# Expert outputs scattered to one row per token and choice, and summed into X on the chip

**Profiler page.** How to read it: one execution, slowest core, us unless ns; L and a number is a source line. 1 busy time by engine, 2 the same in 40 slices (tenths; PEclk the granted TensorE clock), 3 DMA queues, 4 the chain that set the end, 5 groups by cost and what they waited for, 6 DMA issues and landing times.

```text
span 1234.9 us, 16836 instructions
## 1 busy us (share of the span) xinstructions
PE 1011.0 (82%) x5262; PEld 653.1 (53%) x5262; DVE 826.9 (67%) x1922; ACT 492.9 (40%) x963; POOL 454.4 (37%) x396
## 2 busy tenths in 40 slices
PE   3669863586777699999999999999999952998991
PEld 1356553244654455555556555555765631676761
DVE  7769997888958677777777777777756872232310
ACT  3879965653457422222222222222232310545450
POOL 6768883435623420000000000000005673577776
PEclk9889986798998699999999999999998975999996
DMA  2486771000002400000810000000001324556532
GB/s 80 150 275 230 238 238 37 0 1 1 1 2 81 158 18 18 17 25 17 338 39 1 18 26 17 23 19 1 18 18 48 108 95 123 109 89 132 88 36 23
DMA packets 66450, 91.29 MB, mean 74 GB/s; under 512 B 10191, under 2 KB 44337, under 8 KB 65873
## 3 DMA queue, kind: packets, MB, share of 16 engines
q1 hardware_dynamic: 52593, 81.77, 20.8%
q0 software_dynamic: 13504, 8.62, 4.9%
q10 hardware_dynamic: 288, 0.10, 0.0%
HBM read 46.51 MB, written 44.80 MB: 74 GB/s over the span
## 4 chain that ended last, share of the span: by engine, by line
PE 52%; DVE 14%; issue 12%; POOL 10%; ACT 6%; DMA 4%; SPq 2%; POOLq 0%; ACTq 0%; DVEq 0%
PE banks L1697 44%; POOL out_dram L1169 3%; POOL expert_in_scratch L1131 3%; PE banks L1732 2%; DMA out_dram<-arena 2%; POOL arena L1028 1%; DVE arena L742 1%; DVE banks L735 1%; POOL arena L1017 1%; DMA band_scratch<-arena 1%; DMA arena<-band_scratch 1%; SPq L775 1%; DVE q_small L703 1%; SPq L815 1%; PE banks L1537 1%
## 5 line engine op out<-in xcount | busy, mean ns | idle before, releaser
L1697 PE MATMUL banks<-arena 128*128 128x128 f32 (+3 forms) x1480 | 379.4, 395 | 10.5 <-ACT arena L1493 9.3
L1697 PEld LDWEIGHTS banks<-arena 128*128 128x128 f32 (+1 forms) x1480 | 201.9, 190 | 84.6 <-issue 63.1
L1169 POOL DMA_INDIRECT out_dram<-arena x80 | 126.1, 1577 | 70.4 <-issue 40.4
L1422 ACT ACTIVATE arena<-banks 128x512 f32<-128x512 f32 x64 | 38.2, 597 | 174.1 <-PE banks L1732 174.1
L1127 POOL IOTA arena<- 128x32 f32 x1 | 0.2, 215 | 251.8 <-DVE ttt_proj_wT L2264 251.8
L1697 PEld LDWEIGHTS banks<-ttt_proj_w,arena 128*128 128x128 f32 x512 | 67.8, 194 | 31.7 <-issue 29.2
L1537 PE MATMUL banks<-arena 128*32 128x64 f32 (+1 forms) x1024 | 63.4, 227 | 20.3 <-DVE arena L2011 20.3
L2203 DVE TENSOR_TENSOR arena<-arena,banks 128x512 f32<-128x512 f32 x64 | 44.0, 688 | 51.5 <-PE banks L1697 51.4
L1125 POOL TENSOR_TENSOR router_x<-router_x,router_b 128x256 f32<-128x256 f32 x1 | 0.7, 728 | 205.3 <-ACT router_b L1447 205.3
L1537 PEld LDWEIGHTS banks<-arena 128*32 128x32 f32 x1024 | 60.8, 116 | 28.5 <-DVE arena L2011 25.8
L1131 POOL DMA_INDIRECT expert_in_scratch<-arena,put_at x64 | 63.0, 984 | 28.8 <-issue 25.3
(11 more groups left out here) (348 smaller groups left out, 2130.9 us busy)
## 6 DMA issues: line engine op xcount, KB each, us to landing
band_scratch<-arena SPq DMA_DIRECT2D x32, 512.0 KB, 3.9
arena<-band_scratch SPq DMA_DIRECT2D x128, 128.0 KB, 3.0
arena<-expert_in_scratch SPq DMA_DIRECT2D x14, 589.5 KB
expert_in_scratch<-arena SPq DMA_DIRECT2D x4, 1244.5 KB
expert_in_scratch<-arena SPq DMA_DIRECT2D x5, 982.5 KB
arena<-kT_scratch SPq DMA_DIRECT2D x16, 256.0 KB, 2.7
arena<-k_scratch SPq DMA_DIRECT2D x16, 256.0 KB, 2.6
arena<-in_L_ffn_W_dram SPq DMA_DIRECT2D x16, 256.0 KB
```

The costliest lines, as they stand in the source:

```text
L1169: pool.indirect_dma_start(out=out_rows_dram, out_offset=bass.IndirectOffsetOnAxis(ap=y_at[0:r, s, j:j + 1], axis=0), in_=yo[0:r, q, j % 4, ...
L1422: nc.scalar.activation(hT[:, q, :], bank[2][:], ACT.Copy).then_inc(tt["hT"].sem, tt["hT"].unit)
L1697: return nc.tensor.matmul(out_, lhsT, rhs, start=start, stop=stop)
```

**Old kernel.**

- time, median of 3: 1233.82 us (1231.97 to 1236.74)
- profiled execution: 1236.68 us, its span 1234.9 us
- TensorE busy: 1011.0 us (82%)
- VectorE busy: 826.9 us (67%)
- ScalarE busy: 492.9 us (40%)
- GpSimd busy: 454.4 us (37%)
- DMA bytes: 91.29 MB
- granted TensorE clock, mean: 0.928

**Task.**

```python
gate_vals, exp_idx = jax.lax.top_k(probs, K)                 # K = 2, E = 8
capacity = int(np.ceil(CF * T * K / E))                      # T = 4096: 1229
pos = jnp.sum((jnp.cumsum(oh, axis=0) - oh) * oh, axis=-1)
keep = pos < capacity
buf = buf.at[eidx, pos_c].add(jnp.where(keep[:, None], xk, 0.0))
h = jax.nn.gelu(jnp.einsum('ecd,edf->ecf', buf, W1) + b1[:, None, :], approximate=True)
ye = jnp.einsum('ecf,efd->ecd', h, W2) + b2[:, None, :]
gathered = ye[eidx, pos_c] * (gv * keep.astype(gv.dtype))[:, None]
out = jnp.sum(gathered.reshape(K, T, Dx), axis=0)
...
x = x + _L1_ffn_ref(_layernorm(x, axis=-1), ...)
```

**Change tried.** Scatters no longer add. For the first seven experts a tile's rows go to `choice_rows_scratch`, at row (choice x 4096 + token); for the eighth to `last_rows_scratch`, at row token. Both are cleared with zeros by twelve stores, issued after the loads of the second step of the test-time training. GpSimd no longer waits for earlier scatters or for the store of X. When the seventh expert's rows have landed, SyncE loads both choices in four quarters; VectorE adds them to X, the first two quarters inside the last expert. When the eighth's rows have landed they are loaded and added in quarters, and each quarter of X is stored.

```diff
--- before.py
+++ after.py
@@ -438,7 +438,15 @@
         powers = sb("powers", P, 3, 2 * TPB)
         put_at = sb("put_at", P, NA, dt=U32)
         buf_dram = nc.dram_tensor("expert_in_scratch", (ROWS, RW), F32, kind="Internal").ap()
-        out_rows_dram = out.rearrange("b t d -> (b t) d")
+        choice_dram = nc.dram_tensor("choice_rows_scratch", (TOPK * T, D), F32, kind="Internal").ap()
+        last_dram = nc.dram_tensor("last_rows_scratch", (T, D), F32, kind="Internal").ap()
+        ZY = 8
+        N_CLEARED = (TOPK + 1) * T // (P * ZY)
+        cleared = k_saved[0].again(NB // 2)
+        choice_in = [k_load[0].again(NB * STEPS), k_load[1].again(NB * STEPS), q_load[0].again(NB // 2), q_load[1].again(NB // 2)]
+        last_in = [band_saved[0].again(NB), band_saved[1].again(NB), band_saved[2].again(NB), k_saved[1].again(NB // 2)]
+        choice_added = ns["grad"].again(3 * STEPS)
+        last_added = ns["sq"].again(3 * STEPS)
 
         rt = {"raw": xT5_mm.again(NB), "lx": xT5_ready.again(NB), "logits": res_ready.again(NB), "apart": logits_shifted,
               "gated": e_exp.again(NB * NG + NT), "step": fp4_step.again(9 + 4 * 2 * NB), "prefix_mm": wqT_mm.again(2),
@@ -469,6 +477,8 @@
         yo = view(o10, 3, TPB, D)
         o10 += 3 * TPB * D
         assert o10 <= 17000, o10
+        choice_rows = view(17000, TOPK, NB, TPB * D)
+        last_rows = view(17000 + TOPK * NB * TPB * D, NB, TPB * D)
         b1_n = sb("b1_n", NE * FCH, P)
         b1_T = sb("b1_T", P, NE * FCH)
         b1_s = sb("b1_s", P, 2, FCH)
@@ -870,6 +880,10 @@
                     sp.dma_start(buf_dram[ROWS - rest:, :], fill[0:rest, 0, :]).then_inc(filled.sem, filled.unit)
                     assert rest <= P and n_filled + 1 == N_FILLED
 
+            for dram, rows in ((choice_dram, TOPK * T), (last_dram, T)):
+                for r0 in range(0, rows, P * ZY):
+                    sp.dma_start(dram[r0:r0 + P * ZY, :].rearrange("(p r) d -> p (r d)", r=ZY), zeros[:, 0:ZY * D]).then_inc(cleared.sem, cleared.unit)
+
             sp.wait_ge(tt["gV"].sem, tt["gV"].at(STEPS * NT))
 
             def load_q(g, s):
@@ -879,11 +893,9 @@
             o_v = out.rearrange("b (p c) d -> p b (c d)", c=TPB)
 
             def store_x(q):
-                sp.wait_ge(x3_ready.sem, x3_ready.at((q + 1) * NB // NQ))
+                sp.wait_ge(last_added.sem, last_added.at(q + 1))
                 sl = slice(q * NB // NQ, (q + 1) * NB // NQ)
                 sp.dma_start(o_v[:, sl, :], XB[:, sl, :]).then_inc(stored.sem, stored.unit)
-            for q in range(NQ - 1):
-                store_x(q)
             sp.wait_ge(f_hr.sem, f_hr.at(NB * HC))
             sp.wait_ge(f_o.sem, f_o.at(NB))
 
@@ -907,7 +919,6 @@
 
             load_w(0, 0)
             load_w(1, 1)
-            store_x(NQ - 1)
             sp.wait_ge(scattered.sem, scattered.at(NA))
             for q, (c0, c1) in enumerate(PIECES):
                 for k, dst in ((0, bn_l), (1, b2_l)):
@@ -922,8 +933,22 @@
                     load_rows(2 * i + s + 2, s)
                     load_w(2 * i + s + 2, s)
 
+            def rows_of(dram, first, q):
+                return dram[first:first + T, :].rearrange("(b p c) d -> p b (c d)", p=P, c=TPB)[:, q * NB // NQ:(q + 1) * NB // NQ, :]
+
+            for q in range(3):
+                sp.wait_ge(yo_put[q].sem, yo_put[q].at(YO_BASE[q] + ISSUED[q] * (NE - 1)))
+            for q in range(NQ):
+                sl = slice(q * NB // NQ, (q + 1) * NB // NQ)
+                for k in range(TOPK):
+                    sp.dma_start(choice_rows[:, k, sl, :], rows_of(choice_dram, k * T, q)).then_inc(choice_in[q].sem, choice_in[q].unit)
             for q in range(3):
                 sp.wait_ge(yo_put[q].sem, yo_put[q].at(YO_BASE[q] + ISSUED[q] * NE))
+            for q in range(NQ):
+                sl = slice(q * NB // NQ, (q + 1) * NB // NQ)
+                sp.dma_start(last_rows[:, sl, :], rows_of(last_dram, 0, q)).then_inc(last_in[q].sem, last_in[q].unit)
+            for q in range(NQ):
+                store_x(q)
             sp.wait_ge(stored.sem, stored.at(NQ))
 
         @block.gpsimd
@@ -1155,20 +1180,23 @@
             for a in range(NA - LATE, NA):
                 scatter(a)
 
-            pool.wait_ge(stored.sem, stored.at(NQ))
-            with pool.Fori(0, NE // 2) as i:
+            def put_rows(e, s, dram, rows):
+                for q in range(3):
+                    pool.wait_ge(y_scaled.sem, y_scaled.at(3 * e + q + 1))
+                    if not isinstance(e, int):
+                        pool.sem_inc(waited.sem, 1)
+                    for j in range(4 * q, min(4 * q + 4, CT)):
+                        r = P if j < CT - 1 else CL
+                        pool.indirect_dma_start(
+                            out=dram, out_offset=bass.IndirectOffsetOnAxis(ap=y_at[0:r, s, j:j + 1], axis=0),
+                            in_=yo[0:r, q, j % 4, :], in_offset=None, bounds_check=rows - 1, oob_is_err=False).then_inc(yo_put[q].sem, yo_put[q].unit)
+
+            pool.wait_ge(cleared.sem, cleared.at(N_CLEARED))
+            with pool.Fori(0, NE // 2 - 1) as i:
                 for s in range(2):
-                    for q in range(3):
-                        pool.wait_ge(yo_put[q].sem, yo_put[q].at(YO_BASE[q] + ISSUED[q] * (2 * i + s)))
-                        pool.sem_inc(waited.sem, 1)
-                    for q in range(3):
-                        pool.wait_ge(y_scaled.sem, y_scaled.at(6 * i + 3 * s + q + 1))
-                        pool.sem_inc(waited.sem, 1)
-                        for j in range(4 * q, min(4 * q + 4, CT)):
-                            r = P if j < CT - 1 else CL
-                            pool.indirect_dma_start(
-                                out=out_rows_dram, out_offset=bass.IndirectOffsetOnAxis(ap=y_at[0:r, s, j:j + 1], axis=0),
-                                in_=yo[0:r, q, j % 4, :], in_offset=None, bounds_check=T - 1, oob_is_err=False, compute_op=ALU.add).then_inc(yo_put[q].sem, yo_put[q].unit)
+                    put_rows(2 * i + s, s, choice_dram, TOPK * T)
+            put_rows(NE - 2, 0, choice_dram, TOPK * T)
+            put_rows(NE - 1, 1, last_dram, T)
 
         @block.scalar
         def _(act):
@@ -2461,8 +2489,12 @@
                 full, rest = slice(0, CT - 1), slice(CT - 1, CT)
                 TT(y_part[:, s, full], bn_l[:, s, full, D + 2], second_at[:, bass.ds(e * CT, CT - 1)], ALU.mult)
                 TT(y_part[0:CL, s, rest], bn_l[0:CL, s, rest, D + 2], second_at[0:CL, bass.ds(e * CT + CT - 1, 1)], ALU.mult).then_inc(at_summed.sem, at_summed.unit)
-                v.tensor_copy(y_at[:, s, full], bn_l[:, s, full, D])
-                v.tensor_copy(y_at[0:CL, s, rest], bn_l[0:CL, s, rest, D])
+                if last:
+                    v.tensor_copy(y_at[:, s, full], bn_l[:, s, full, D])
+                    v.tensor_copy(y_at[0:CL, s, rest], bn_l[0:CL, s, rest, D])
+                else:
+                    v.scalar_tensor_tensor(y_at[:, s, full], second_at[:, bass.ds(e * CT, CT - 1)], float(T), bn_l[:, s, full, D], ALU.mult, ALU.add)
+                    v.scalar_tensor_tensor(y_at[0:CL, s, rest], second_at[0:CL, bass.ds(e * CT + CT - 1, 1)], float(T), bn_l[0:CL, s, rest, D], ALU.mult, ALU.add)
                 dve.wait_ge(at_summed.sem, at_summed.at(e + 1))
                 TT(y_gate[:, s, full], y_part[:, s, full], bn_l[:, s, full, D + 1], ALU.add)
                 TT(y_gate[0:CL, s, rest], y_part[0:CL, s, rest], bn_l[0:CL, s, rest, D + 1], ALU.add).then_inc(at_ready.sem, at_ready.unit)
@@ -2472,8 +2504,24 @@
                 biased(e, s, 0)
                 if not last:
                     rows_ready(e + 1, 1 - s)
+                if last:
+                    add_choices(0)
+                    add_choices(1)
                 biased(e, s, 1)
                 biased(e, s, 2)
+
+            def add_choices(q):
+                sl = slice(q * NB // NQ, (q + 1) * NB // NQ)
+                dve.wait_ge(choice_in[q].sem, choice_in[q].at(TOPK))
+                TT(choice_rows[:, 0, sl, :], choice_rows[:, 0, sl, :], choice_rows[:, 1, sl, :], ALU.add).then_inc(choice_added.sem, choice_added.unit)
+                dve.wait_ge(choice_added.sem, choice_added.at(2 * q + 1))
+                TT(XB[:, sl, :], XB[:, sl, :], choice_rows[:, 0, sl, :], ALU.add).then_inc(choice_added.sem, choice_added.unit)
+
+            def add_last(q):
+                sl = slice(q * NB // NQ, (q + 1) * NB // NQ)
+                dve.wait_ge(last_in[q].sem, last_in[q].at(1))
+                dve.wait_ge(choice_added.sem, choice_added.at(2 * q + 2))
+                TT(XB[:, sl, :], XB[:, sl, :], last_rows[:, sl, :], ALU.add).then_inc(last_added.sem, last_added.unit)
             dve.wait_ge(ex["b1"].sem, ex["b1"].at(1))
             def merge_piece(q):
                 c0, c1 = PIECES[q]
@@ -2504,6 +2552,11 @@
             expert(NE - 2, NE // 2 - 1, 0)
```

(5 more changed lines are left out.)

**Effect.** The kernel needs nearly the same time, 0.49% more.

The changed kernel took 1240.67 us (median of 23 runs, 1233.21 to 1248.09), the kernel before 1235.23 us (23 runs, 1224.95 to 1238.88) in the same sessions. The ratio is 1.0049, with a 95% interval of 1.003 to 1.0069: about 6 us slower.

The account below looks back on a forecast made before the run. TensorE was taken to set the pace until the last expert, then GpSimd's scatters in a 23 us tail. Scatters landed at 1220.3 plus a 15 us round trip gave 1235.3; the forecast was 1236 us, range 1228 to 1246.

Parts of the forecast that it names:

- A scatter without addition is cheap: Expert scatters on GpSimd: 0.97 us each without addition instead of 1.58, pacing at about 1.27 us.
- Worth 14 us at the end: Tail after the last expert: the last six scatters are out at 1218.0 and landed at 1220.3, some 14 us before the old end.
- The round trip takes 15 us and hides its adds: Behind the last scatters: last rows load, X is added and stored, 4.2 MB in about 15 us, adds hidden between.
- VectorE held for about a microsecond: Last expert: adds of the choice rows' first halves may hold VectorE about a microsecond before the last biases.
- TensorE sets the pace before the last expert, so nothing changes there: Until the last expert TensorE sets the pace and scatters barely keep up; only the 23 us tail can win.
- Zeros cost nothing: The 6 MB of zero stores go out under earlier TensorE work and cost nothing.
- the cancellation: At the end: scatters done at 1220.3 us plus 15 us of round trip give 1235.3 us, nearly all given back.
- strongest way to slower: Choice loads late enough to hold VectorE, and loads and stores below streaming rate: adds 6 us, about 1242 us.

**Why the prediction was right in its band, and where its sum was not.**

The measured kernel is slower by 0.49% (0.30% to 0.69%). The main cause is that what the cheaper scatters gain is spent on bringing the rows back and storing X behind them. Counted from the seventh expert's last scaling, GpSimd's last scatter starts 5.6 us earlier than before (at 30.5 us, not 36.1), but from its start to the end it now takes 16.2 us instead of 6.75. With the loads and adds of the last expert's rows left out (and with them that expert's part of the sum), the changed kernel is 7.1 us shorter there, and its ratio to the kernel before is 0.9980 (0.9960 to 1.0000). Two smaller costs then carry it past zero: VectorE held up in the last expert, and a slower expert stage before it.

**A scatter without addition is cheap: right.** It was put at 0.97 us with 1.27 us from one to the next, from the scatter into the expert buffers. It measured 0.99 us and 1.28. With the addition alone put back, it is 1.59 us again.

**Worth 14 us at the end: mis-sized.** The prediction set the landing of the new last scatter, 1220.3 us, against the end of the span before, 1234.9 us. With the addition alone taken away from the kernel before (its scatters then overwrite rows, and the sum is left out) the time from the seventh expert's last scaling to the end fell from 42.8 to 34.2 us, 8.6 us, and the ratio was 0.9946. The end of the kernel before is not a landing but the end of GpSimd's drain, 5.0 us after its last scatter; without addition the drain still ended 6.6 us after it. The landing was seen by SyncE 2.2 us after the last scatter began in the changed kernel. The Trainium skill, page "DMA: Bandwidth & Descriptors", section "Anatomy of one DMA — SWDGE (gpsimd) path", gives a fixed cost of about 2.0 us for a DMA issued from GpSimd; the trace agrees for a scatter without addition, with 2.24 us for the last one's 77 rows of 512 bytes, while the same scatter with the addition took 3.20 us. In the changed kernel the drain ended at 1226.8 and cost nothing, since stores ended at 1235.4. So the forecast was right as a landing (forecast 28.2 us after the seventh expert's last scaling, measured 28.8 us with the addition alone taken away) and wrong as a gain at the end. The sum used it as a landing and was not hurt by this.

**The round trip takes 15 us and hides its adds: right.** From the landing seen at 1221.4 to the end at 1235.4 are 14.0 us; loads and stores ran at up to 408 GB/s where 371 were assumed. The adds of 1.23 us stood between the landings of loads and the issues of stores, and most of their time was hidden.

**VectorE held for about a microsecond: mis-sized, the largest miss at the end.** The last expert's second bias (VectorE's addition of the output bias to its second piece) came 4.7 us late: 20.8 us after the seventh expert's last scaling, against 16.1 before. With the choice adds moved behind the biases it came 3.2 us earlier, the time to the end was 2.6 us shorter, and the ratio fell from 1.0049 to 1.0019. The changed kernel's own trace gives the same 3.2 us, from TensorE's signal for the piece at 1206.25 to the bias at 1209.46. The prediction took the choice rows' loads to start 6 us after the seventh expert's last scaling; they started at 9.2 us, since the seventh expert's last two pieces were scaled only 1.6 us apart, so that six scatters, 1.28 us from one to the next, still had to go out, and the last took 2.2 us to land. The second quarter then landed only 9.2 us after the first issue, and its two adds of 1.23 us stood before the bias.

**TensorE sets the pace before the last expert, so nothing changes there: the step that failed outright.** The prediction had no term for this stretch. From the first expert scatter to the seventh expert's last scaling the changed kernel took 134.4 us, the one before 132.6. Every kernel with scatters 1.28 us apart took 134.3 to 134.5 us, among them the kernel before with the addition alone taken away; with a memset behind each of those scatters, or with the addition put back into the changed kernel, it took 132.6 us. In the slow ones VectorE's first bias of every second expert starts 1.2 to 1.6 us behind TensorE's next matmul, not 0.4, because TensorE's signal that the piece is done is recorded 0.9 to 1.2 us behind the end that the profile models for its last matmul, not 0.01. So TensorE still sets the pace, at a slower one. In the last expert the signal for the second piece came 1.24 us late in the same way, which is most of the other 1.5 us of the late bias. That what GpSimd does between scatters decides this is shown; by which path it delays TensorE's signal is not.

**Zeros cost nothing: not contradicted.** The zero stores alone gave 1.0017 (0.9998 to 1.0036), and the test-time training was no longer with them (440.1 us) than without (441.2 us). The interval leaves room for some 4 us.

Put together: 1.8 us in the expert stage, and 3.9 in the tail (from the seventh expert's last scaling to the end), where the second bias is 4.7 us late (about 3.2 by the hold, the rest by TensorE's late signal) and the rest of the way to the end takes 0.8 us less than before. That is 5.8 us of the 6.1 measured. The prediction of 1236 us had the cancellation right: it forecast a rise of 0.4 us over the span before, and the two costs that it left out or sized too small make the rest. Its range of 1228 to 1246 us held because it was wide enough for them, one of which it had not seen. Its strongest way to slower, 1242 us, came nearest to the measured time, but only half of it happened, so the agreement is in part luck: the choice loads did hold VectorE, while loads and stores kept the streaming rate, and the slower expert stage, which nobody forecast, stood in for them.

**What to carry to other kernels.**

When a scatter that adds is replaced by rows written and read back, count the second round trip at its place on the path: here the landing, the loads, the adds and the stores took 16.2 us from the start of the last scatter, where the kernel before needed 6.75. Work that waits for a DMA must not stand in an engine's queue ahead of work that the end waits for; moving the adds of two quarters behind two biases took 2.6 us off the end in the profile (3.7 us by the ratios, whose intervals overlap). And before a gain is taken from the end of a span, see which instruction ends it: a landing, or an engine's drain.

**What the runs showed of the hardware that was not expected.**

- An indirect DMA of 128 rows of 512 bytes costs GpSimd 1.58 us with the addition and 0.98 us without (means of 80, with nothing else changed), and moves the same bytes in 13504 packets against 4672 (over the whole kernel). The Trainium skill, page "Perfetto Trace Analysis", section "DMA Instruction — SWDGE (GPSIMD)", says that the profiled end of such an instruction is the end of descriptor generation, not of the transfer; the trace agrees, with 0.98 us of instruction for the last scatter (77 rows) and a landing seen 2.24 us after its start.
- After its last scatter GpSimd's drain went on for 5.0 us (with addition) and 6.6 us (without), some 5 us beyond the landing in the latter case.
- Cheaper scatters made another engine later: from the first expert scatter to the seventh expert's last scaling it took 134.3 to 134.5 us in the four kernels whose scatters stood 1.28 us apart, against 132.6 to 132.9 us in the four others, with a memset behind each cheap scatter too. TensorE's signal for the first piece of every second expert is recorded 0.9 to 1.2 us behind the modelled end of its matmuls in the former and 0.01 us in the latter. By which path GpSimd's work does this is open.
